# A second Strassen step inside the last of seven product phases of an adapted feed-forward layer on one core

**Trace summary.** How to read it: one execution, slowest core, us unless ns; L and a number is a source line. 1 busy time by engine, 2 the same in 40 slices (tenths; PEclk the granted TensorE clock), 3 DMA queues, 4 the chain that set the end, 5 groups by cost and what they waited for, 6 DMA issues and landing times.

```text
span 1690.8 us, 21782 instructions
## 1 busy us (share of the span) xinstructions
PE 1680.7 (99%) x8432; PEld 1437.2 (85%) x8432; DVE 1092.4 (65%) x1501; ACT 681.5 (40%) x862; POOL 36.7 (2%) x70
## 2 busy tenths in 40 slices
PE   9999999999999999999999999999999999999998
PEld 6799998888888898888998888888888888888887
DVE  7888888965454689999986344455555545464443
ACT  7776776744222665566642112232233111121110
POOL 0011111110000000000000000000000000000000
PEclk9999999999999999999999999999999999999999
DMA  8978777976666667777666665577676898886764
GB/s 253 282 229 291 254 240 257 325 251 220 224 211 222 207 225 276 275 266 264 245 234 246 221 223 199 197 230 250 229 230 220 306 331 299 309 314 241 261 234 153
DMA packets 180287, 420.25 MB, mean 249 GB/s; under 512 B 50740, under 2 KB 90260, under 8 KB 175544
## 3 DMA queue, kind: packets, MB, share of 16 engines
q1 hardware_dynamic: 169960, 380.95, 65.9%
q0 software_dynamic: 9216, 33.56, 5.6%
q10 hardware_dynamic: 1008, 4.34, 0.9%
HBM read 272.76 MB, written 146.03 MB: 248 GB/s over the span
## 4 chain that ended last, share of the span: by engine, by line
PE 97%; DVE 2%; ACT 0%; DMA 0%; issue 0%; DVEq 0%
PE acc L1518 71%; PE cps L1387 15%; PE cps L1437 4%; PE acc L1421 3%; PE acc L1354 2%; PE acc L1471 1%; PE cps L1447 0%; DVE w_lo L975 0%; DVE x_q L986 0%; PE cps L1457 0%; PE acc L1493 0%; DMA st<-in_L_ffn_kernel 0%; DVE g L1012 0%; PE cps L1455 0%; DVE g L1003 0%
## 5 line engine op out<-in xcount | busy, mean ns | idle before, releaser
L1518 PE MATMUL acc<-w_hi,y_t 128*128 128x512 f32 x3584 | 991.7, 390 | 2.0 <-issue 1.0
L1518 PEld LDWEIGHTS acc<-w_hi,y_t 128*128 128x128 f32 x3584 | 665.3, 188 | 136.6 <-issue 2.1
L1518 PE MATMUL acc<-w_lo,y_t 128*128 128x512 f32 x1792 | 552.9, 390 | 0.0
L1518 PEld LDWEIGHTS acc<-w_lo,y_t 128*128 128x128 f32 x1792 | 336.3, 188 | 71.5
L713 ACT COPY x_q<-x_raw 32x512 f32<-32x512 f32 x248 | 269.6, 1087 | 21.1 <-DVE x_lo L993 13.4
L1387 PE MATMUL cps<-cw,x_hi 128*128 128x256 f32 (+2 forms) x1088 | 243.9, 312 | 0.4 <-DVE x_lo L1172 0.4
L752 ACT CAST y_t<-g 128x1024 fp32r<-128x1024 f32 x95 | 100.2, 1054 | 331.7 <-PE acc L1518 298.2
L1113 DVE TENSOR_TENSOR g<-acc,g 128x1024 f32<-128x1024 f32 x96 | 117.3, 1223 | 163.8 <-PE acc L1421 114.3
L1073 DVE TENSOR_TENSOR y_t<-g,y_t 128x1024 fp32r<-128x1024 f32 x95 | 116.1, 1222 | 102.0 <-ACT y_t L752 101.7
L1387 PE MATMUL cps<-cw,x_lo 128*128 128x384 f32 (+2 forms) x768 | 180.9, 283 | 0.0
L1387 PEld LDWEIGHTS cps<-cw,x_hi 128*128 128x128 f32 x1088 | 176.4, 189 | 3.6 <-DVE x_lo L1172 1.2
(11 more groups left out here) (127 smaller groups left out, 1006.6 us busy)
## 6 DMA issues: line engine op xcount, KB each, us to landing
g<-A SPq DMA_DIRECT2D x80, 512.0 KB, 4.7
g<-U SPq DMA_DIRECT2D x80, 512.0 KB, 6.2
A<-g SPq DMA_DIRECT2D x64, 512.0 KB, 4.6
g<-in_x SPq DMA_DIRECT2D x64, 512.0 KB, 6.2
out<-g SPq DMA_DIRECT2D x64, 512.0 KB, 3.5
x_raw<-in_x SPq DMA_DIRECT2D x31, 1024.0 KB, 5.2
U<-g SPq DMA_DIRECT2D x48, 512.0 KB, 4.1
g<-in_L_ffn_kernel POOLq DMA_DIRECT2D x32, 512.0 KB, 6.5
```

The lines of the kernel that those rows point to most:

```text
L1518: ins = T.matmul(acc[:, b, m, :], y_buf[b][:, c, part, :], wt[:, k % SLOTS, m * 512:(m + 1) * 512], start=(c == 0 and part == 0 and wt is ...
```

**Starting point.**

- median of 3 runs: 1693.38 us (1692.72 to 1695.52)
- the profiled execution, its own time: 1692.59 us
- its span in the trace: 1690.8 us
- PE (TensorE matmul) busy: 1680.7 us, 99%
- DVE (VectorE) busy: 1092.4 us, 65%
- ACT (ScalarE) busy: 681.5 us, 40%
- POOL (GpSimd) busy: 36.7 us, 2%
- moved by DMA: 420.25 MB, 249 GB/s

**Computes.**

```python
def reference(x, cond_128, fside_S_0, conv_weight, c_weight, gate, kernel, bias, lora_A, lora_B, lora_A_shared, lora_B_shared):
    # x: (32, 128, 2048)
    y = conv_general_dilated(x, conv_weight, (1,), [(4, 4)], feature_group_count=4)
    y = y + (cond_128 @ c_weight.T)[:, :, None] + fside_S_0[None, :, None]
    base = y @ kernel + bias                            # 4096 rows of 2048
    y = y.reshape(8, 512, 2048)                         # gate: (8, 16), rank 32
    A_eff = einsum('bn,nri->bri', gate, lora_A)
    B_eff = einsum('bn,nor->bor', gate, lora_B)
    delta = einsum('bor,btr->bto', B_eff, einsum('bri,bti->btr', A_eff, y))
    delta += einsum('or,btr->bto', lora_B_shared, einsum('ri,bti->btr', lora_A_shared, y))
    return x + base + delta.reshape(x.shape)
```

**Patch.** Phases 0 to 5 keep their products. The 16 units of phase 6 become 8 passes. A pass takes two tiles as a 2 by 2 block of halves (tile j, column half h) and does a second Strassen step: seven products of 4 chunks x 3 matmuls of 512 columns, each into one PSUM bank of 512 columns, and 8 matmuls for the low-rank terms. P2, P3 and P4 are summed in the same banks as low-rank terms. ScalarE copies P1 out of PSUM; VectorE forms four sums of inputs, two sums of products (U2, U3), and makes ten additions of 512 columns into the output tiles, in a fixed order with the splits of later parts.

S4 is stored where A12 was, by a transfer that adds (in phase 2, issued by GpSimd), so that S2 isn't stored and phase 6 has no subtraction; signs elsewhere are turned to suit. The residual x is added onto the loaded U4 tile by such a transfer too. GpSimd forms the weights' sums V4 to V7 of B22 in phase 3, and the 14 half chunks of weights are split into free weight slots, the convolution's buffers and others, six of them in phase 5 and eight from its last unit on. Ax, quarters of A12 and outputs are loaded a pass ahead. The low-rank term of the last unit of phase 5 moves into that unit.

```diff
+EV_P1, EV_P2, EV_P6, EV_L11, EV_P5, EV_P7, EV_L22, EV_P3, EV_L12, EV_P4, EV_L21 = range(1, 12)
+EVS = 11
+EV_OF = (EV_P1, EV_P2, EV_P6, EV_P5, EV_P7, EV_P3, EV_P4)
+ADD_E1, ADD_U2, ADD_L11, ADD_P5, ADD_P5B, ADD_U3B, ADD_L22, ADD_U3_21, ADD_L12, ADD_L21 = range(1, 11)
+ADDS = (("E1", 0, 0, None), ("U2", 0, 1, None), (EV_L11, 0, 0, ADD_E1), (EV_P5, 0, 1, ADD_U2), (EV_P5, 1, 1, None),
+        ("U3", 1, 1, ADD_P5B), (EV_L22, 1, 1, ADD_U3B), ("U3", 1, 0, None), (EV_L12, 0, 1, ADD_P5),
+        (EV_L21, 1, 0, ADD_U3_21))
+NADD = len(ADDS)
+LAST_ADD = (ADD_L11, ADD_L22, ADD_L12, ADD_L21)
+YS = 5
...
+        pair_w = [(w_hi[:, k], w_lo[:, k]) for k in (4, 5, 6)] + [
+            (xh_flat[:, k * HALF:(k + 1) * HALF], xl_flat[:, k * HALF:(k + 1) * HALF]) for k in range(2)] + [
+            (cw_flat[:, 0:HALF], cw_flat[:, HALF:2 * HALF])] + [(w_hi[:, k], w_lo[:, k]) for k in (7, 8, 9, 10, 0, 1, 2, 3)]
+        y_part = [cw_flat[:, 2 * HALF:3 * HALF].rearrange("p (c h o) -> p c h o", h=2, o=P)] + [
+            y_t[:, b, h * 4:(h + 1) * 4] for b in range(2) for h in range(2)]
+        s_one, s_two = (xq_flat[:, k * 512:(k + 1) * 512] for k in range(2))
+        e1_buf, u2_sum, u3_sum = xq_flat[:, 1024:1536], xq_flat[:, 1536:2048], xq_flat[:, 1024:1536]
+        ap_flat = a_parts[:].rearrange("p c r -> p (c r)")
+        pass_ax = [[ax_hl[:, j] for j in range(2)],
+                   [ap_flat[:, j * 256:(j + 1) * 256].rearrange("p (k o) -> p k o", o=P) for j in range(2)]]
+        pass_y = [y_in_buf, other]
+        part_src = [[y[0][:, 0:512], y[0][:, 512:HALF], s_two, s_one, s_one, s_two, y[1][:, 512:HALF]] for y in pass_y]
+        V1, V3 = B22[0:4][:, :, 0:512], B22[4:8][:, :, 512:HALF]
+        V2 = B22[4:8][:, :, 0:512]
+        PAIR_SRC = [V1, V2, V6_d, V5_d, V7_d, V3, V4_d]
+        pass_bank = {EV_P1: cps[:, 0, :], EV_L11: cps[:, 1, :], EV_P6: cps[:, 2, :], EV_P5: cps[:, 3, :],
+                     EV_P7: acc[:, 0, 0, :], EV_L22: acc[:, 0, 1, :], EV_L12: acc[:, 1, 0, :], EV_L21: acc[:, 1, 1, :]}
+        pass_out = [[g[:, 6], g[:, 0]], [g[:, 7], g[:, 1]]]
...
+            def load_pass_out(q, j):
+                p = 2 * q + j
+                if q >= 2:
+                    sp.wait_ge(stage_out[j], 16 * (QU // 2) + 32 * (q - 1))
+                elif j == 0:
+                    sp.wait_ge(stage_out[q], 16 * (QU // 2))
+                else:
+                    sp.wait_ge(u4_out[q], 16 * (NP // 2))
+                sp.wait_ge(u4_out[p % 2], 16 * (p // 2 + 1))
+                sp.dma_start(pass_out[q % 2][j], U4_d[p]).then_inc(stage_in[j], 16)
+            def load_pass_y(q, j):
+                u = QU + 2 * q + j
+                if q == 1:
+                    sp.wait_ge(bias_ready, 2)
+                    sp.wait_ge(diff_ready, NP)
+                else:
+                    sp.wait_ge(y_lo_ready, QU + 7 * (q - 1))
+                    sp.wait_ge(sums_ready, 4 * (q - 1))
+                sp.wait_ge(y_in[j], 16 * (y_index(u) // 2))
+                sp.dma_start(pass_y[q % 2][j], A12_d[u % NP]).then_inc(y_in[j], 16)
...
+            def store_pass(q, n):
+                j, h = ((0, 0), (1, 1), (0, 1), (1, 0))[n]
+                sp.wait_ge(pass_added, NADD * q + LAST_ADD[n])
+                sp.dma_start(out[2 * (2 * q + j)][:, HALF + h * 512:HALF + (h + 1) * 512],
+                             pass_out[q % 2][j][:, h * 512:(h + 1) * 512]).then_inc(stage_out[j], 16)
...
-                    for i, (ready, buf, dst) in enumerate(((s1_ready, s1_buf, S1_d), (s2_ready, s2_buf, S2_d))):
-                        sp.wait_ge(ready, p + 1)
-                        sp.dma_start(dst[p], buf).then_inc(s_out[i], 16)
+                    sp.wait_ge(s1_ready, p + 1)
+                    sp.dma_start(S1_d[p], s1_buf).then_inc(s_out[0], 16)
...
-            store_stage(NU - 1)
+            load_b(QU)
+            for j in range(2):
+                load_pair(10 + j)
+                load_pass_ax(0, j)
+            load_pass_out(0, 0)
+            load_pass_out(0, 1)
+            for q in range(QS):
+                if q >= 1:
+                    store_pass(q - 1, 2)
+                    store_pass(q - 1, 3)
+                if q + 1 < QS:
+                    for j in range(2):
+                        load_pass_y(q + 1, j)
+                        load_pass_ax(q + 1, j)
+                if q == 0:
+                    load_pair(12)
+                    load_pair(13)
+                    sp.wait_ge(evac_u, NP)
+                    sp.dma_start(U4_d[NP - 1], u2_buf[1]).then_inc(u4_out[1], 16)
+                    store_stage(QU - 1)
+                if q + 1 < QS:
+                    load_b(QU + 2 * q + 2)
+                    for j in range(2):
+                        load_pass_out(q + 1, j)
+                store_pass(q, 0)
+                store_pass(q, 1)
+            store_pass(QS - 1, 2)
+            store_pass(QS - 1, 3)
...
+            pool.wait_ge(y_lo_ready, 2 * NP)
+            for p in range(NP):
+                pool.wait_ge(s2_ready, p + 1)
+                V.dma_start(A12_d[p], s2_buf, accum_op=ALU.add).then_inc(s_out[1], 16)
+            b11, b12, b21, b22 = (xq_flat[:, k * 512:(k + 1) * 512] for k in range(4))
+            pool.wait_ge(x_lo_ready, 2 * (NV - 1))
+            for c in range(NCH // 2):
+                if c >= 1:
+                    pool.wait_ge(form_out, 64 * (NCH + c))
+                V.dma_start(xq_flat[:, 0:HALF], B22[c]).then_inc(form_in, 16)
+                V.dma_start(xq_flat[:, HALF:2 * HALF], B22[c + 4]).then_inc(form_in, 16)
+                pool.wait_ge(form_in, 64 * NCH + 32 * (c + 1))
+                V.tensor_tensor(b22, b22, b12, ALU.subtract).then_inc(form_done, 1)
+                V.tensor_tensor(b12, b12, b11, ALU.subtract).then_inc(form_done, 1)
+                pool.wait_ge(form_done, 4 * NCH + 4 * c + 2)
+                V.tensor_tensor(b11, b22, b11, ALU.add).then_inc(form_done, 1)
+                pool.wait_ge(form_done, 4 * NCH + 4 * c + 3)
+                V.tensor_tensor(b21, b21, b11, ALU.subtract).then_inc(form_done, 1)
+                pool.wait_ge(form_done, 4 * NCH + 4 * c + 4)
+                for src, dst in ((b22, V7_d), (b12, V5_d), (b11, V6_d), (b21, V4_d)):
+                    V.dma_start(dst[c], src).then_inc(form_out, 16)
+            for q in range(QS):
+                for j in range(2):
+                    u = QU + 2 * q + j
+                    pool.wait_ge(stage_in[j], 16 * ((u - NP) // 2 + 1))
+                    if q >= 1:
+                        pool.wait_ge(pass_added, NADD * (q - 1) + (ADD_E1, ADD_P5B)[j])
+                    V.dma_start(pass_out[q % 2][j], x[2 * (2 * q + j)][:, HALF:L], accum_op=ALU.add).then_inc(pass_res[j], 16)
...
+            def pass_copy(q):
+                act.wait_ge(pass_ev, EVS * q + EV_P1)
+                if q >= 1:
+                    act.wait_ge(pass_added, NADD * (q - 1) + ADD_U3_21)
+                else:
+                    act.wait_ge(form_out, 64 * (NCH + 4))
+                A.copy(e1_buf, pass_bank[EV_P1]).then_inc(pass_copied, 1)
...
+            def lo_part(n):
+                dve.wait_ge(y_hi_ready, QU + n + 1)
+                V.tensor_tensor(y_part[n % YS][:, :, 1, :], part_src[n // 7 % 2][n % 7].rearrange("p (k o) -> p k o", o=P),
+                                y_part[n % YS][:, :, 0, :].bitcast(F32), ALU.subtract).then_inc(y_lo_ready, 1)
+            def pass_sums(q, which):
+                a11, a12 = pass_y[q % 2][0][:, 0:512], pass_y[q % 2][0][:, 512:HALF]
+                a21, a22 = pass_y[q % 2][1][:, 0:512], pass_y[q % 2][1][:, 512:HALF]
+                if which == 0:
+                    for j in range(2):
+                        dve.wait_ge(y_in[j], 16 * (y_index(QU + 2 * q) // 2 + 1))
+                    if q == 0:
+                        dve.wait_ge(form_out, 64 * (NCH + 4))
+                    else:
+                        dve.wait_ge(y_lo_ready, QU + 7 * (q - 1) + 6)
+                    V.tensor_tensor(s_one, a21, a22, ALU.add).then_inc(sums_ready, 1)
+                    dve.wait_ge(sums_ready, 4 * q + 1)
+                    V.tensor_tensor(s_two, s_one, a11, ALU.subtract).then_inc(sums_ready, 1)
+                elif which == 1:
+                    dve.wait_ge(sums_ready, 4 * q + 2)
+                    dve.wait_ge(y_lo_ready, QU + 7 * q + 3)
+                    V.tensor_tensor(s_two, a12, s_two, ALU.subtract).then_inc(sums_ready, 1)
+                else:
+                    dve.wait_ge(y_lo_ready, QU + 7 * q + 4)
+                    V.tensor_tensor(s_one, a11, a21, ALU.subtract).then_inc(sums_ready, 1)
+            def pass_u2(q):
+                dve.wait_ge(pass_ev, EVS * q + EV_P6)
+                dve.wait_ge(pass_copied, q + 1)
+                if q >= 1:
+                    dve.wait_ge(pass_u, 2 * q)
+                    dve.wait_ge(pass_added, NADD * (q - 1) + ADD_U2)
+                V.tensor_tensor(u2_sum, pass_bank[EV_P6], e1_buf, ALU.add).then_inc(pass_u, 1)
```

(170 more changed lines are left out.)

163 lines of the change are left out of this document (121 added, 42 removed).

**After the run.** Run time stayed within half a per cent, down by 0.31%.

| | before | after |
|---|---|---|
| median of 8 runs | 1693.05 us | 1687.92 us (1686.19 to 1689.06) |
| ratio | | 0.9969, 95% interval 0.9958 to 0.998 |
| span of the profiled execution | 1690.8 us | 1686.0 us (own time 1687.76 us) |
| TensorE matmuls | 8432 | 8336 |
| TensorE / VectorE busy | 1680.7 / 1092.4 us | 1663.1 / 1147.2 us |

What follows compares the result with a forecast made beforehand. TensorE was taken to bound the kernel where the change acts, so the number of matmuls and keeping it fed count. 1693.4 - 21.8 (matmuls) - 1.2 (end) + 3 (start) = 1673.4 us; predicted 1673.5, range 1668 to 1684.

Steps and rivals of the forecast that it cites:

- Fewer matmuls are worth their full pace: Phase 6: 96 matmuls fewer (832 to 736) at an unchanged 0.227 us each, worth 21.8 us; a pass lasts 20.9 us.
- VectorE at 82% doesn't stall a settled pass: Passes of phase 6: VectorE works 17.1 of 20.9 us, 82% against 47% before; no stall expected in a settled pass.
- The start of the passes costs 3 us: Pass 0: weight splits, phase 5's last evacuations, pass 0's parts and transfers meet; fifth product needs them; 3 us of stalls.
- The clock: TensorE in phase 6: busy without a gap at the full granted clock before; matmul pace of 0.227 us kept.
- Phase 2 costs nothing: Stretch through phase 2: VectorE 83% busy and S4's adding store holds its buffer, but a unit leaves ample time: 0.
- The end gives 1.2 us back: Kernel end: last addition falls from 1.23 to 0.69 us and the last store is half as large: about 1.2 us less.
- The strongest way to a slower kernel: passes set by VectorE's chain and the loads: Each pass: VectorE's ordered chain waits on x's adding transfer and loads, 3.2 us lost per pass: 1699 us; slower 0.06.

**Why the prediction was wrong.**

**What decided the outcome.** The kernel went from 1693.05 to 1687.92 us, 5.1 us less, where 1673.5 was forecast with a range from 1668 to 1684. The saved matmuls were all there; more than half of their worth was lost in one place, the start of the passes: TensorE waited 10.6 us ahead of product P3 of pass 0 (the sixth of its seven), and then ran at half the clock for 3.5 us. It waited for VectorE to empty the PSUM banks of phase 5's last unit, an operation that stood in VectorE's order behind three that waited for transfers. With three things set right there and nothing else (that evacuation moved forward on VectorE, the last two weight pieces loaded sooner, the first residual addition behind what TensorE needs) the wait was gone, and the kernel took 1681.38 us, 6.5 less; its ratio to before was 0.9936 (0.9922 to 0.9951) instead of 0.9969 (0.9958 to 0.998). With the inputs of pass 1 earlier as well, and GpSimd's forms held back, the kernel took 1676.92 us, ratio to before 0.9903. That is the change with its saving largely kept: 16.2 us, measured beside the kernel before, of the 19.9 forecast.

**The balance of the two profiled spans** (1690.8 and 1686.0 us):

| | us |
|---|---|
| 96 matmuls fewer, at 0.227 | -21.8 |
| end: last addition and store, from the last matmul's end 4.5 to 3.8 | -0.7 |
| wait ahead of P3 in pass 0 | +10.7 |
| 8 matmuls at half the clock: 3.57 us from the first start to that of the ninth, for 1.82 | +1.8 |
| settled passes 21.1 us (126.6 for six, from pass 1 to pass 7), not the 20.9 forecast, x8 | +1.7 |
| start of phase 3, measured between low-rank terms of phases 1 and 4 (711.48 - 709.64) | +1.8 |
| up to phase 1 (411.5 - 409.8) | +1.7 |
| sum | -4.8 |

The spans differ by 4.8. The line before the sum is scatter: in the eight profiled executions, whose work up to there is the same, phase 1's first low-rank term starts at 409.3 to 411.5 us.

The same stretches in the profiles of the edited kernels, beside the medians (us):

| | median | up to phase 1 | phases 1 to 4 | passes |
|---|---|---|---|---|
| before | 1693.05 | 409.8 | 709.6 | |
| the change | 1687.92 | 411.5 | 711.5 | 181.1 |
| evacuation forward | 1683.99 | 410.9 | 711.7 | 176.5 |
| two weight loads forward | 1684.95 | 409.3 | 711.5 | 180.9 |
| both, residual addition later | 1681.38 | 409.3 | 711.8 | 174.5 |
| GpSimd's forms held back | 1685.23 | 411.5 | 709.6 | 181.6 |
| both, residual addition later, inputs of pass 1 earlier | 1678.93 | 410.0 | 714.1 | 173.7 |
| all of these | 1676.92 | 410.8 | 709.6 | 173.1 |

**Step by step.**

- *Fewer matmuls are worth their full pace.* Right to within 1.7 us: 8432 to 8336, and a settled pass runs without a wait, but in 21.1 us where 92 matmuls at 0.227 make 20.9.
- *VectorE at 82% doesn't stall a settled pass.* It doesn't, and the share is lower. In the changed kernel the passes 1 to 7 show no wait of TensorE, with VectorE busy 29.8 of 40 us in a stretch of them. That is 75%: the sum of 0.69 us an operation counted too much, as those that follow each other directly start some 0.61 us apart (two of them at 1523.72 and 1524.33).

```profile
1560.00:1600.00 40.00, 40.00 (x176) 32.74 (x176) 29.80 (x47) 11.12 (x18) 3.51 (x4) 1.00 0.85 229
```

- *The start of the passes costs 3 us.* This is the term that failed: 10.7 us of wait and 1.8 us of slow matmuls, 12.5 in all. The prediction had named what meets there, the weight splits, the last evacuations and the transfers, and put 3 us on it as an estimate. It looked for the stall at the fifth product, for the splits; it came at the sixth, for the banks. It left out that VectorE works in the order of its program and that three of the operations ahead of the evacuation wait for transfers. With the evacuation alone moved forward the wait fell from 10.6 to 4.9 us; with the two loads alone moved forward it stayed at 9.6. The transfers were slow with the DMA engines full: a busy share of 1.01 to 1.06 from 1505 to 1515 us, and weight pieces took up to 11.9 us from issue to landing, where 7.4 is the median of that buffer's loads since 1440 us. With the weight loads ahead of pass 1's input tiles, those took 12.6 us instead of 7.4.
- *The clock.* The sum had it at full level throughout. It fell from 2.4 to 1.2 GHz (granted 1.00 to 0.50) during the wait and stayed there for 3.5 us after the restart. The Trainium skill, TensorE: Matmul & The Clock Gate, Part 1, names these two as the states of the gate that one will see and puts a 512-column matmul at 426.7 ns from start to start in the lower one; the trace agrees, with 0.427 us.
- *Phase 3.* Not in the sum, and put at nothing without a reason. GpSimd forms the new weights' sums there just when VectorE has the split of the next weights on the path: four splits took 7.95 us instead of 4.62, the split of the shared A 1.48 instead of 0.42, and TensorE waited 1.6 us. In the changed kernel's trace the first of the four, from 912.70, is nearly over when GpSimd's first addition starts at 913.80, and takes 1.22 us; the other three take 2.3 each. With GpSimd held back by four units the splits took 4.63 us and the wait was 0.3 us. The Trainium skill, SBUF — State Buffer, Who interferes with whom, says that a VectorE instruction with both inputs in SBUF contends with a GpSimd instruction that reads SBUF; the trace agrees: the splits have both inputs in SBUF, and returned to their length when GpSimd's additions were elsewhere.
- *Phase 2 costs nothing.* Right: the adding stores of S4 took 9.4 us from issue to landing (median) where S2's plain ones had taken 5.2, and TensorE didn't feel it: with GpSimd's forms held back, the stretch from phase 1 to phase 4 took 709.6 us, as before.
- *The end gives 1.2 us back.* 0.7: VectorE's part came as forecast (1.23 to 0.69), the store hardly shortened.
- *The strongest way to a slower kernel: passes set by VectorE's chain and the loads.* It didn't come about in settled passes, but in pass 0 this very mechanism made the miss. Once pass 0 was mended, 2.8 us of it turned up in pass 1: an order that is set right passes the wait on to the next late transfer. And with the tiles of pass 1 early as well, 1.8 us came up there for the low part of B, which ran 5.3 us after its high part was ready, with VectorE at work nearly all that time.

**Left open.** The 0.2 us by which a settled pass is longer. In passes 1 to 7 the matmuls that take an operand from the convolution's old weight buffer are followed by the next start after 0.231 to 0.234 us on average, and so are most low-rank ones (0.231), the rest after 0.227 to 0.230; no run moved an operand. Whether the start can be made free of waits was not tried either: with all the edits one of 1.9 us for B's low part is left.

**What to carry to other kernels.**

When a stage gives way to one of another shape, cost the seam on its own: write down the in-order list of each engine there, mark which entries wait for a transfer, and look at what stands behind them; summed busy time shows nothing of this. Free the buffers that the next product needs before anything that waits for DMA, and issue that product's loads before those of the pass after it; the second without the first gained nothing in the passes here (180.9 us for 181.1). A wait of TensorE there can cost more than its length, as the slow clock outlasts it (12.5 us here for a wait of 10.7); and work that is put on an idle GpSimd isn't free if VectorE's two-input work is on the path at that time.

**What the runs showed of the hardware.**

- Clock. Behind the 10.6 us wait TensorE ran on at 1.2 GHz for 3.5 us, behind one of 4.9 us for 5.9; behind one of 2.8 us the level fell only 0.8 us after the restart and cost 8 matmuls of 0.427. With the whole start mended and GpSimd's forms held back it fell 1.2 us after a wait of 1.9 us; with the forms in their old place it stayed up behind one of 1.8 us in the passes, but fell during one of 2.9 us in phase 3, where it had stayed up behind one of 2.0 us in another run. A shorter wait can thus save less than its length: 5.7 us less wait made the passes 4.5 us shorter.
- Adding transfers of 512 KB, issued by GpSimd, took 9.4 us (phase 2) and 7.5 us (passes) from issue to landing, medians; plain stores of phase 2, 5.0.
- GpSimd's additions of 512 columns in phase 3 took from 1.3 to 2.36 us; the three beside VectorE's longer splits took 2.1 to 2.3: both engines lose.
